# Embedding gathers issued in groups of four that wait for each other, and four state copies moved from VectorE to ScalarE

**Profile.** How to read it: one execution, slowest core, us unless ns; L and a number is a source line. 1 busy time by engine, 2 the same in 40 slices (tenths; PEclk the granted TensorE clock), 3 DMA queues, 4 the chain that set the end, 5 groups by cost and what they waited for, 6 DMA issues and landing times.

```text
span 666.8 us, 7361 instructions
## 1 busy us (share of the span) xinstructions
PE 597.5 (90%) x2580; PEld 188.3 (28%) x2580; DVE 542.7 (81%) x292; ACT 399.6 (60%) x644; POOL 442.5 (66%) x303
## 2 busy tenths in 40 slices
PE   0157449999999999999999999999999999999897
PEld 0012112323333333333333333333333333322243
DVE  0047529899989898989999998989898989899800
ACT  0040054786767676767676777777685858566132
POOL 5777507587878588888888888886788862432000
PEclk9997588999999999999999999999999999999999
DMA  3397979487878686978787786869595949040000
GB/s 100 80 229 203 205 195 220 130 180 197 177 167 201 171 192 134 235 144 220 152 215 164 200 179 184 180 183 195 168 208 156 212 154 217 15 94 0 9 8 0
DMA packets 41671, 104.57 MB, mean 157 GB/s; under 512 B 16897, under 2 KB 25665, under 8 KB 33442
## 3 DMA queue, kind: packets, MB, share of 16 engines
q1 hardware_dynamic: 32562, 100.53, 63.3%
q0 software_dynamic: 8192, 2.11, 3.5%
q10 hardware_dynamic: 880, 1.46, 0.7%
HBM read 99.08 MB, written 4.20 MB: 155 GB/s over the span
## 4 chain that ended last, share of the span: by engine, by line
PE 81%; POOL 5%; DMA 4%; DVE 4%; issue 3%; ACT 2%; SPq 1%; DVEq 0%; ACTq 0%; POOLq 0%
PE acc L515 63%; POOL gath L246 5%; PE pair_sum L487 5%; PE pair_sum L495 4%; PE pair_sum L502 4%; DVE prod L314 3%; PE pair_sum L508 2%; PE rep L569 2%; DMA m_rep<-x_scratch 2%; ACT rep L405 2%; DMA gath<-in_tables,rows_sb 1%; PE rep L561 1%; PE rep L562 1%; DMA x_scratch<-gath 1%; DVE z_sb L319 0%
## 5 line engine op out<-in xcount | busy, mean ns | idle before, releaser
L314 DVE TENSOR_TENSOR prod<-m_rep,rep 128x2048 f32<-128x2048 f32 x227 | 503.1, 2281 | 25.8 <-ACT rep L405 14.8
L515 PE MATMUL acc<-prod,w_sb 128*64 128x512 f32 x1816 | 413.8, 605 | 32.8 <-DVE prod L314 22.1
L405 ACT COPY rep<-state 32x512 f32<-32x512 f32 x504 | 292.7, 581 | 62.4 <-DVE prod L314 55.5
L246 POOL DMA_INDIRECT gath<-in_tables,rows_sb x256 | 245.7, 960 | 90.6 <-issue 84.7
L515 PEld LDWEIGHTS acc<-prod,w_sb 128*64 128x64 f32 x1816 | 126.8, 139 | 312.0 <-issue 259.6
L257 POOL TENSOR_TENSOR prod_pool<-m_rep,xb 128x2048 f32<-128x2048 f32 x29 | 132.5, 4571 | 55.4 <-ACT xb L415 34.3
L257 POOL TENSOR_TENSOR prod_pool<-x_rot,x_rep 128x2048 f32<-128x2048 f32 x14 | 64.1, 4576 | 26.7 <-DMA x_rot<-x_scratch 23.6
L398 ACT ACTIVATE sums_sq<-pair_sum 128x1024 f32<-128x1024 f32 x32 | 32.9, 1029 | 52.4 <-PE pair_sum L487 52.4
L487 PE MATMUL pair_sum<-x0c,sel_sb 32*128 32x512 f32 x128 | 38.9, 686 | 25.2 <-DMA x0c<-x_scratch 24.0
L515 PE MATMUL acc<-prod_pool,w_sb 128*64 128x512 f32 x232 | 54.7, 592 | 0.0
L377 ACT ACTIVATE state<-pair_sum 128x512 f32<-128x512 f32 x16 | 9.6, 597 | 72.5 <-PE pair_sum L508 72.5
(11 more groups left out here) (27 smaller groups left out, 84.4 us busy)
## 6 DMA issues: line engine op xcount, KB each, us to landing
m_rep<-x_scratch SPq DMA_DIRECT2D x256, 256.0 KB, 10.5
x_rot<-x_scratch SPq DMA_DIRECT2D x32, 512.0 KB
x_rep<-x_scratch SPq DMA_DIRECT2D x16, 512.0 KB
gath<-in_tables,rows_sb POOLq DMA_INDIRECT x256
x_scratch<-gath SPq DMA_DIRECT2D x16, 256.0 KB, 2.1
x0c<-x_scratch SPq DMA_DIRECT2D x32, 64.0 KB, 2.0
w_sb<-in_w ACTq DMA_DIRECT2D x2, 512.0 KB, 4.3
m_rep<-z_sb SPq DMA_DIRECT2D x12, 64.0 KB, 2.3
```

Of the source, the lines that this page charges most:

```text
L246: pool.indirect_dma_start(out=gath[p % 2][:, g, :], out_offset=None, in_=tables, in_offset=bass.IndirectOffsetOnAxis(ap=rows_sb[:, n:n + 1 ...
L314: nc.vector.tensor_tensor(prod[:, number % RING], in0, in1[:, None, :].to_broadcast([128, 2, PAIR]), ALU.mult).then_inc(unit_ready, 1)
L405: last = nc.scalar.copy(rep[v][M * q:M * q + M, CHUNK * a:CHUNK * a + CHUNK], state[l - 1][K * a + M * v:K * a + M * v + M, :])
L515: last = nc.tensor.matmul(acc[K * a:K * a + K, :], w, src[:, k, CHUNK * a:CHUNK * a + CHUNK], start=start and k == 0, stop=stop and k == 1)
```

**Timings so far.**

| | before |
|---|---|
| time, median of 3 runs | 664.25 us (661.88 to 667.46) |
| profiled execution: time, span | 668.56 us, 666.8 us |
| granted TensorE clock, mean | 0.971 |
| TensorE (PE) busy | 597.5 us, 90% |
| VectorE (DVE) busy | 542.7 us, 81% |
| GpSimd (POOL) busy | 442.5 us, 66% |
| ScalarE (ACT) busy | 399.6 us, 60% |
| 256 gathers, busy on GpSimd | 245.7 us, 960 ns each |

**Reference program.**

```python
e = stack([tbl_f[ids[:, f]] for f in range(32)], axis=1)          # 1024 x 32 x 16
x0 = xk = e
for W in (W0, W1, W2):                                             # 32 x hk x 64
    xk = relu(einsum('bmd,bhd,mhk->bkd', x0, xk, W))
    outs.append(sum(xk, axis=2))
h = concat([concat(outs, axis=1), dense_ctx], axis=1)
h = maximum(h @ W_top1 + b_top1, 0)
h = maximum(h @ W_top2 + b_top2, 0)
y = h @ W_top3
```

**Patch.** Before, GpSimd issues the gathers of the first two blocks at once, waits for the first layer 0 and issues on to gather 55. After it, the first block's 16 gathers are issued at once; then, up to gather 71, every group of four is issued when all gathers before it have landed. The wait for layer 0 is gone. Behind gather 71 the order is as it was. Of the 16 copies of the first state into rep, VectorE made eight (second half of rep[0] and of rep[1]); now it makes the four of rep[0], and ScalarE the other twelve.

```diff
+            def landed(n):
+
+                p = (n - 1) // GPP
+                pool.wait_ge(gathered[p % 2], 16 * (GPP * (p // 2) + n - GPP * p))
...
             pool.wait_ge(rows_ready, 1)
-            gather(0, 2 * GPP)
-
-            pool.wait_ge(l0_done, 1)
-            gather(2 * GPP, 56 - 2 * GPP)
+            gather(0, GPP)
+
+            for n in range(GPP, 56, 4):
+                landed(n)
+                gather(n, 4)
             layer0_product(2)
-            gather(56, 16)
+            for n in range(56, 72, 4):
+                landed(n)
+                gather(n, 4)
...
             dve.wait_ge(state_ready[0], 1)
-            for v in range(2):
-                for q in range(Q):
-                    last = nc.vector.tensor_copy(rep[v][M * q:M * q + M, CHUNK:PAIR], state[0][K + M * v:K + M * v + M, :])
-                last.then_inc(first_rep, 1)
+            for q in range(Q):
+                last = nc.vector.tensor_copy(rep[0][M * q:M * q + M, CHUNK:PAIR], state[0][K:K + M, :])
+            last.then_inc(first_rep, 1)
...
                 dve.wait_ge(rep1_ready, i + 1)
-                if i == 0:
-                    dve.wait_ge(first_rep, 2)
...
             replicate(0, 0, 1)
-            replicate(0, 1, 1)
+            replicate(0, 1)
```

**After the run.** The kernel now needs 2.9% more time.

The changed kernel takes 682.25 us (median of 10 runs, 681.33 to 685.45) beside 663.13 us of the kernel before (median of 10 runs, 660.86 to 667.46). The ratio is 1.0288, 95% interval 1.0261 to 1.0315: 19 us slower.

The account below looks back on a forecast made before the run. The prediction took the second block's arrival (gathers, store, x_rot) to bound the start and TensorE from about 100 us; 5 to 6 us lost there and perhaps 2 more made 664 + 7, so 671 us, range 661 to 682.

Parts of the forecast that it names:

- The price of one wait: Wait after each four gathers at the start: 6.4 us with idle queues, 11.7 us while m_rep loads run.
- 5 to 6 us lost: Second block's store: lands at about 64 to 65 us instead of 58.9, so 5 to 6 us lost.
- mostly fits their slack: Third and fourth blocks: they come 12 to 16 us later, which was said to cost little because of their slack.
- 2 us left over: GpSimd's first shared product: becomes nearly late, for perhaps 2 us more.
- the wait for layer 0 and the moved copies would bring nothing: Start: the removed pause cost nothing; ScalarE's copies free VectorE some 2.8 us early, but it only waits longer for x_rot.
- the way to a time of 661 us: Rival: four outstanding gathers land within about 3 us under load, second block still stored behind m_rep loads; no separate chance given.

**Why the prediction was right in direction and too small.**

**Main cause: the waits between the groups of gathers, and nothing else.** With the waits taken out and the moved copies kept, the kernel takes 663.29 us, as before (ratio 0.9992); with the copies put back and the waits kept it takes 682.17 us, as the change. GpSimd stands still in 14 waits for 56.8 us in all (the idle times ahead of the 14 groups, summed). It had 22.9 us of waiting in the same stretch without them (21.5 us for the third block's x_rot, 1.4 us for its first shared product), and the ordinary gap of 0.30 us ahead of each group isn't new (14 x 0.30 = 4.2 us). 56.8 - 22.9 - 4.2 leaves 29.7 us, and its product for the fourth block's layer 0 does begin 29.6 us later than without waits (163.79 us beside 134.18 us).

**The price of one wait was nearly right.** Four gathers were priced at 6.4 us with idle queues and 11.7 us beside the m_rep loads. They took 6.3 us where the DMA engines moved 5 GB/s and 13.6 us where they moved 220 GB/s. The chain of the changed kernel has the last gather of each of these two groups, from its issue to its landing: start, us, what.
```profile
39.48 9.64 DMA gath<-in_tables,rows_sb
...
61.67 2.34 DMA gath<-in_tables,rows_sb
```
With idle queues it landed 2.34 us after its issue began. The Trainium skill, DMA: Bandwidth & Descriptors, section "Anatomy of one DMA — SWDGE (gpsimd) path", gives about 2.0 us of fixed cost, mostly the receipt of the write. The trace's 2.34 us is near that figure; what it is made of no run here shows. Beside the loads the last gather landed 9.64 us after its issue began. The Trainium skill says on the same page, section "Queues, rings and completion order", that a DMA engine takes turns between queues a packet at a time. Whether that is what stretches 2.34 to 9.64 us no run here shows.

**First step that failed: "5 to 6 us lost" at the second block.** The second block's store was forecast to land at 64 to 65 us instead of 58.9 us. It landed at 66.2 us, 1 to 2 us later than that. And the 58.9 us was itself late: it was read from one execution of 668.56 us, of a kernel whose median is 663.13 us; in a second trace of the same kernel, and in the one without waits, the store landed at 57.2 us. So the store came 9.0 us later, and the two sides of the forecast have a like share in the error. VectorE's product of the second block shows the same: it began at 77.33 us in the changed kernel and at 71.57 us in the trace that was read, but at 66.73 us in the second trace and at 68.09 us without waits. With waits for the second block's gathers alone the kernel took 671.47 us (ratio 1.0127), 8.4 us more. There TensorE began its work behind the second block's layer 0 9.9 us later than without waits, and 1.4 us came back in the next forty matmuls, which took 10.20 us instead of 11.62 us.

**Second step that failed: the later blocks' delay "mostly fits their slack", with 2 us left over.** The waits of the ten later groups alone cost 10 us (673.65 us, ratio 1.0151). The forecast had the third and fourth blocks 12 to 16 us late; in the changed kernel their reads began 16.1 and 20.2 us later than without waits, and GpSimd's product of the fourth block, which stands behind the gathers in GpSimd's order of work, 29.6 us later. Without waits that product is done 12.0 us before TensorE asks for it. In the changed kernel TensorE asks for it at 164.2 us instead of 150.8 us, 13.4 us later, and waits for 29.6 - 12.0 - 13.4 = 4.2 us. A little before, it waits 2.41 us for the fourth block's x0c, since the block's last gathers landed late. After both waits it works at a lower granted clock. The windows of the changed kernel show it, and below them two of the kernel without waits, from the same matmuls on to the eight that read GpSimd's product, and from these on: window, length, busy time of each engine, mean granted TensorE clock, share of DMA time, GB/s.
```profile
144.60:154.30 9.70, 9.69 (x29) 2.69 (x29) 8.71 (x5) 7.29 (x11) 4.20 (x5) 0.65 0.97 279
...
168.30:172.00 3.70, 3.65 (x10) 0.84 (x12) 0.00 (x0) 0.00 (x0) 2.87 (x3) 0.54 0.12 24
```
```profile
133.70:150.80 17.10, 16.79 (x74) 4.89 (x74) 17.10 (x10) 13.97 (x23) 13.05 (x10) 1.00 1.02 208
150.80:154.00 3.20, 3.20 (x16) 0.82 (x14) 3.20 (x2) 0.26 (x1) 3.20 (x1) 1.00 0.25 83
```
The clock behind the waits is 0.65 and 0.54 of full speed: for part of the first stretch and nearly all of the second 1.2 GHz was granted, and 2.4 GHz (1.00) where TensorE had run with no pause above 0.26 us. The matmuls of these stretches began this long after one another with and without the waits: four took 2.0 instead of 1.1 us, the 24 behind them 7.7 instead of 6.0 us, and the eight that read GpSimd's product 3.5 instead of 1.8 us. That is 4.3 us. Both waits and the clock make 10.9 us; 1.4 us of it had been won ahead of them, in forty matmuls behind the second block's layer 0. The timeline lines of these forty, in the changed kernel and without waits:
```profile
104.22 10.20 PE L520 MATMUL acc<-prod,w_sb 128*64 128x512 f32 x40 [8.91 <-ACT state L382]
```
```profile
94.46 11.62 PE L514 MATMUL acc<-prod,w_sb 128*64 128x512 f32 x40 [8.91 <-ACT state L376]
...
134.84 3.91 PE L514 MATMUL acc<-prod,w_sb 128*64 128x512 f32 x16
139.01 1.94 PE L514 MATMUL acc<-prod,w_sb 128*64 128x512 f32 x8 [0.26 <-DVE prod L316]
```
The 9.5 us that remain are the second part of the loss: from the second block's layer 0 to the fifth slot (a slot is one layer of one block) the changed kernel needs 79.5 us, the one without waits 70.0 us. The first part is the 9.8 us by which it comes later to that layer 0's end.

**The two halves add up to the whole.** At the fifth slot the run with the second block's waits is 8.5 us behind the run without any, that with the later waits 11.0 us, the whole change 19.2 us; at the end of the span the same three numbers stand. Nothing is lost or regained in the last 507 us. That the sum comes out so closely is in part chance: of the 11.0 us, 2.4 us were there already behind the second block's layer 0, where two traces of the kernel before lie 7.6 us apart, and the wait for the fourth block's x0c was 0.22 us with the later waits alone, beside 2.41 us in the whole change.

**What was right:** the direction; that the wait for layer 0 and the moved copies would bring nothing (663.29 us with both changed and the waits taken out); and that the gathers wouldn't land within 3 us under load, the way to a time of 661 us. Groups issued beside the loads waited up to 8.0 us from the end of their last issue.

**How firmly it stands.** The cause is shown by taking it out and by splitting it. That the second half goes through the order in GpSimd's queue is shown by moving its product ahead of four gathers: TensorE's wait for it vanished and 5.9 us were won up to the fifth slot. But TensorE then waited 2.62 us for GpSimd's next product and 4.6 us went again, so the time fell only to 679.66 us, with a wide interval (ratio 1.0145 to 1.0277) that overlaps that of the change. The part of the wait for the fourth block's x0c and of the clock behind it was not taken out alone. Why one start of the same kernel is 7 us later than another (spans of 666.8 and 659.4 us) wasn't tried.

**What to carry to other kernels.**

A wait for all outstanding transfers, on an engine that also computes, delays everything behind it in that engine's queue: sum the waits over the whole queue, take off the idle time that was there already, and compare what is left with the slack at the next place where the bottleneck asks that engine for something. Price it where the other queues are busy: the same landing took 2.3 us alone and 9.6 us beside a bulk load. And hold the profiled execution's time against the median first: here it lay 5.4 us above, VectorE's product of the second block began 3.5 to 4.8 us later in it than in the trace without waits and in a second trace of the kernel, and the loss worked out against it came out too small.

**What the runs showed of the hardware that was not expected.**

A pause of TensorE cost more than its length. After 2.41 us and 4.19 us without work the granted clock of the next stretches was 0.65 and 0.54, and eight matmuls took 3.56 us instead of 1.89 us. After 1.75 us, with the copies put back, it was 0.79; after 0.86 us, with the later waits alone, it stayed at 1.00. The length of the pause alone doesn't settle it: after 8.91 us without work the same forty matmuls took 11.62 us without waits and 10.20 us in the changed kernel, at a granted clock of 0.75 and 0.86; why, no run shows.
